# Embedding rows fetched by columns of 32 samples, with the field on the partition axis, instead of by tiles of 128 samples

**Profiler page.** The page is one execution under the profiler, slowest core; times in us unless marked ns, Lnnn a source line. Parts: engine busy times, 40 slices in busy tenths (PEclk is TensorE's granted clock), DMA queues, the critical chain, the costliest instruction groups (busy, mean ns, idle before and its releaser), DMA issues.

```text
span 264.7 us, 3671 instructions
## 1 busy us (share of the span) xinstructions
PE 232.7 (88%) x1292; PEld 197.2 (75%) x1292; DVE 182.0 (69%) x210; ACT 164.2 (62%) x239; POOL 126.2 (48%) x118
## 2 busy tenths in 40 slices
PE   1898956967698999999899999998999999779996
PEld 1877653644386878898687889877788998669994
DVE  3486956697885789767779986678988669552200
ACT  5927514354549889624888963487898157789122
POOL 4778777887877787877778885000000000000000
PEclk9997967799779999999999999999999999999999
DMA  6996014222201332221033222002311100000000
GB/s 186 308 374 183 6 23 67 42 38 39 32 5 13 65 47 36 38 37 9 6 56 58 36 40 36 6 0 41 61 25 33 30 16 1 0 2 1 2 0 0
DMA packets 19559, 13.23 MB, mean 50 GB/s; under 512 B 13867, under 2 KB 18379, under 8 KB 19332
## 3 DMA queue, kind: packets, MB, share of 16 engines
q1 hardware_dynamic: 15892, 12.05, 18.5%
q0 software_dynamic: 3648, 0.94, 4.2%
HBM read 10.35 MB, written 2.62 MB: 49 GB/s over the span
## 4 chain that ended last, share of the span: by engine, by line
PE 64%; DVE 15%; ACT 13%; issue 5%; DMA 1%; SPq 0%; DVEq 0%; ACTq 0%
PE gz_ps L489 13%; PE x_ps L460 8%; ACT gram_sb L689 7%; PE x_ps L461 7%; PE x_ps L462 7%; PE sel_ps L441 6%; DVE prod_lo L869 4%; ACT prod_hi L689 3%; PE gz_ps L579 3%; PE gz_ps L479 3%; DVE gram_sb L989 2%; DVE prod L893 2%; PE gz_ps L481 2%; PE gz_ps L480 2%; PE t_ps L424 2%
## 5 line engine op out<-in xcount | busy, mean ns | idle before, releaser
L378 POOL DMA_INDIRECT emb<-tbl_dram,ids_sb x114 | 126.0, 1105 | 37.2 <-issue 34.5
L869 DVE TENSOR_TENSOR prod_lo<-prod,prod_hi 128x1024 fp32r<-128x1024 f32 x48 | 58.6, 1220 | 20.8 <-ACT prod_hi L689 20.8
L689 ACT ACTIVATE prod_hi<-prod 128x1024 fp32r<-128x1024 f32 x64 | 60.4, 948 | 19.5 <-DVE prod L893 17.9
L893 DVE TENSOR_TENSOR prod<-sel_ps,base_sb 128x1024 f32<-128x1024 f32 x48 | 58.5, 1221 | 10.2 <-PE sel_ps L441 8.7
L460 PE MATMUL x_ps<-prod_hi,w_hi 128*128 128x512 f32 x96 | 40.2, 419 | 7.0 <-DVE prod_lo L869 5.4
L689 ACT ACTIVATE gram_sb<-gz_ps 128x320 f32<-128x320 f32 x64 | 42.7, 775 | 4.5 <-PE gz_ps L481 4.4
L461 PE MATMUL x_ps<-prod_lo,w_hi 128*128 128x512 f32 x96 | 39.0, 406 | 0.0
L489 PEld LDWEIGHTS gz_ps<-gram_sb,w_sb 128*128 128x128 f32 x312 | 37.1, 192 | 2.4 <-ACT gram_sb L689 1.4
L462 PE MATMUL x_ps<-prod_hi,w_lo 128*128 128x512 f32 x96 | 38.8, 404 | 0.0
L489 PE MATMUL gz_ps<-gram_sb,w_sb 128*128 128x128 f32 x312 | 37.7, 276 | 0.1
L441 PE MATMUL sel_ps<-embT,sel_r 79*128 79x512 f32 x96 | 32.7, 424 | 2.5 <-DVE prod L893 2.5
(11 more groups left out here) (125 smaller groups left out, 299.8 us busy)
## 6 DMA issues: line engine op xcount, KB each, us to landing
e_dram<-emb_split SPq DMA_DIRECT2D x64, 40.0 KB
e_diag<-e_dram SPq DMA_DIRECT2D x128, 20.0 KB
w_sb<-w_dram SPq DMA_DIRECT2D x1, 2496.0 KB, 14.6
emb<-tbl_dram,ids_sb POOLq DMA_INDIRECT x114, 2.7
wt_sb<-wt_dram SPq DMA_DIRECT2D x2, 512.0 KB
gram_sb<-tables_a_dram SPq DMA_DIRECT2D x1, 640.0 KB, 4.2
gram_sb<-tables_b_dram SPq DMA_DIRECT2D x1, 640.0 KB, 6.5
prod<-w0a_dram SPq DMA_DIRECT2D x1, 448.0 KB, 7.1
```

The source lines that it names most:

```text
L378: pool.indirect_dma_start(emb[:, tile, f * D:(f + 1) * D], None, tables[f], bass.IndirectOffsetOnAxis(ap=ids_sb[:, tile * F + f:tile * F + ...
L689: return nc.scalar.activation(o, i, ACT.Copy)
L869: return nc.vector.tensor_tensor(o, whole, hi, ALU.subtract)
L893: nc.vector.tensor_tensor(prod[:, s, :, :], sel_ps[s % 2][:, :, :], base, ALU.mult).then_inc(mult_done, 1)
```

**Old kernel.**

| | before |
|---|---|
| median of 3 runs | 266.83 us (263.94 to 269.09) |
| profiled execution: time, span | 266.45 us, 264.7 us |
| TensorE (PE) busy | 232.7 us, 88% |
| VectorE (DVE) busy | 182.0 us, 69% |
| ScalarE (ACT) busy | 164.2 us, 62% |
| GpSimd (POOL) busy | 126.2 us, 48% |
| chain that ended last | PE 64%, DVE 15%, ACT 13%, issue 5% |
| DMA packets | 19559, 13867 of them under 512 B |

**Computes.**

```python
e = jnp.stack([tbl_0[ids[:, 0]], ..., tbl_38[ids[:, 38]]], axis=1)      # (512, 39, 16)
x, outs = e, []
for W in (W0, W1):                                                       # (128, 39*39), (128, 128*39)
    inter = (x[:, :, None, :] * e[:, None, :, :]).reshape(B, -1, D)      # all pairs, D = 16
    x = jnp.einsum('bid,hi->bhd', inter, W)                              # (512, 128, 16)
    outs.append(x.sum(axis=-1))
z = jnp.concatenate(outs, axis=-1)                                       # (512, 256)
h = jnp.concatenate([z, dense_ctx], axis=1)                              # dense_ctx (512, 16)
h = jnp.maximum(h @ W_top1 + b_top1, 0.0)                                # 512 wide
h = jnp.maximum(h @ W_top2 + b_top2, 0.0)                                # 256 wide
y = h @ W_top3
```

**Change tried.** 32 fields are now fetched by indirect DMA for all samples, and 7 (tables of 1,000 rows) by one-hot matmuls for all samples. One indirect DMA takes 4 samples x 32 fields (field on the partition) from the 32 tables laid end to end; 8 of them make a column, 128 the batch. A column goes to DRAM and comes back as `x_f`, field x (sample, dimension) (columns 0 to 2: the large fields are moved within SBUF), and is split there; nothing is transposed. The samples-on-partitions layout for the second layer is read back from DRAM. The work of all tiles is one list of steps; the places of `split_x`, `base_rows`, `transpose_x1` and `gram` in it are tables. The low part of the embeddings moves to partition 64, so that the selecting matmuls have 103 rows instead of 79.

```diff
+NS = 7
+NL = F - NS
+FIELDS_A = [f for f in range(F) if SIZES[f] == ROWS_A][0:NS]
+LOOKUPS = B * NL // P
+PER_COL = LOOKUPS // ALL
+LO = 64
+ROWS = LO + F
+BUFS = 3
+DIRECT = BUFS
+G_START = [14, 13, 12, 11]
+G_STEPS = [(0, 2), (2, 3), (3, 5), (5, 6), (6, 8), (8, 10), (10, 11), (11, 13), (13, 14), (14, 16)]
+G_LAST = [(0, 2), (2, 4), (4, 6), (6, 8), (8, 10)]
+SPLIT_AT = 10
+LATE_COLS = 6
+def base_step(k):
+    return STEPS * (k - 1) + (1 if k <= LATE_COLS else 0)
+def split_step(k):
+    return base_step(k) - (1 if k <= LATE_COLS else 2)
+BASE_AT = {base_step(k): k for k in range(1, ALL)}
+SPLIT_X_AT = {split_step(k): k for k in range(1, ALL)}
...
         @block.sync
+            def store_rows(k):
+                sp.wait_ge(looked_up[k], 16 * PER_COL)
+                sp.dma_start(bass.AP(rows_dram, k * CB * NL * D, [[D, P], [P * D, PER_COL], [1, D]]),
+                             rows_sb[:, k * PER_COL:(k + 1) * PER_COL, :]).then_inc(rows_stored[k], 16)
+            def load_x(k):
+                t, cols = k // COLS, slice(k * CB, (k + 1) * CB)
+                if k >= BUFS:
+                    sp.wait_ge(x_lo_done, k - BUFS + 1)
+                sp.wait_ge(small_stored[t], 16)
+                sp.dma_start(x_f[NL:F, k % BUFS, :].rearrange("f (s d) -> f s d", d=D),
+                             small_dram[cols, :, :].rearrange("s f d -> f s d")).then_inc(x_small_in[k % BUFS], 16)
+                if k >= DIRECT:
+                    sp.wait_ge(rows_stored[k], 16)
+                    sp.dma_start(x_f[0:NL, k % BUFS, :].rearrange("f (s d) -> f s d", d=D),
+                                 rows_dram[cols, :, :].rearrange("s f d -> f s d")).then_inc(x_in[k % BUFS], 16)
...
+            for t in range(TILES):
+                k = COLS * (t + 1)
+                store_emb(t)
+                diagonals(t, 0)
+                diagonals(t, 1)
+                if t < TILES - 1:
+                    store_rows(k + 1)
+                    load_x(k + 1)
+                diagonals(t, 2)
+                diagonals(t, 3)
+                if t < TILES - 1:
+                    store_rows(k + 2)
+                    load_x(k + 2)
+                    store_rows(k + 3)
+                    load_x(k + 3)
+                    load_emb(t + 1)
...
         @block.gpsimd
-            for t in range(TILES):
-                look_up(t)
+            pool.wait_ge(index_ready, 1)
+            for i in range(LOOKUPS):
+                pool.indirect_dma_start(
+                    rows_sb[:, i, :], None, tables,
+                    bass.IndirectOffsetOnAxis(ap=index_sb[:, i:i + 1], axis=0),
+                ).then_inc(looked_up[i // PER_COL], 16)
...
         @block.tensor
-                if first:
-                    for q in range(4):
-                        transpose_emb(tile, q)
+            for n in range(END):
+                k, s = divmod(n, STEPS)
+                if n in BASE_AT:
+                    base_rows(BASE_AT[n])
+                if n + 3 < END:
+                    partners(n + 3)
+                if s > 0:
+                    main(n)
+                for i in grams(n):
+                    gram(i)
+                if layer2_at(n):
+                    layer2(*layer2_at(n))
+                if s == 0:
+                    main(n)
+                if n in TURN_AT:
+                    transpose_x1(TURN_AT[n])
...
         @block.scalar
+            def split_x(k):
+                if k >= 2:
+                    act.wait_ge(sel_done, STEPS * (k - 1))
+                if k < DIRECT:
+                    act.wait_ge(looked_up[k], 16 * PER_COL)
+                    if k > 0:
+                        act.wait_ge(rows_lo_done, k)
+                    copy(rows_hi[:, :, :], rows_sb[:, k * PER_COL:(k + 1) * PER_COL, :]).then_inc(rows_hi_done, 1)
+                    act.wait_ge(rows_hi_done, k + 1)
+                    to = embT[0:NL, k % 2, :].rearrange("f (l j d) -> f l j d", j=PER, d=D)
+                    for j in range(PER):
+                        copy(to[:, :, j, :], rows_hi[j * NL:(j + 1) * NL, :, :].bitcast(F32))
+                    act.wait_ge(x_small_in[k % BUFS], 16 * (k // BUFS + 1))
+                    copy(embT[NL:F, k % 2, :], x_f[NL:F, k % BUFS, :]).then_inc(x_hi_done, 1)
+                else:
+                    act.wait_ge(x_small_in[k % BUFS], 16 * (k // BUFS + 1))
+                    act.wait_ge(x_in[k % BUFS], 16 * (k // BUFS))
+                    copy(embT[0:F, k % 2, :], x_f[:, k % BUFS, :]).then_inc(x_hi_done, 1)
...
+            for n in range(END):
+                k, s = divmod(n, STEPS)
+                if n + 1 < END:
+                    products_hi(n + 1)
+                if n in SPLIT_X_AT:
+                    split_x(SPLIT_X_AT[n])
```

More of the change, by code:

```diff
@@ L19 @@
 COLS = P // CB
+ALL = TILES * COLS
 NG, GB = 4, 8
@@ L32 @@
          12500, 1000, 1000, 125000, 125000, 1000, 1250, 125000, 12500, 12500]
[L33 to L46, removed]
+ROWS_A, SPAN_A = 1000, 8
+KEYS_A = ROWS_A // SPAN_A
+NS = 7
+NL = F - NS
+FIELDS_A = [f for f in range(F) if SIZES[f] == ROWS_A][0:NS]
+ORDER = [f for f in range(F) if f not in FIELDS_A] + FIELDS_A
+WA = SPAN_A * D
+LOOKUPS = B * NL // P
+PER_COL = LOOKUPS // ALL
 LAST = STEPS - 1
@@ L87, in pair_tables @@
     return partner, left
[L90 to L94, removed]
-    return uses
[L98 to L114, removed]
@@ L117 @@
[L117 to L140, removed]
@@ new lines, with t_uses, t_count, grams @@
+SPLIT_X_AT = {split_step(k): k for k in range(1, ALL)}
+TURN_AT = {STEPS * (k + 1) + (1 if k + 2 <= LATE_COLS else 0): k for k in range(ALL)}
+def t_uses():
+    uses = [("base", 0)]
+    for n in range(END + 1):
+        if n in BASE_AT:
+            uses.append(("base", BASE_AT[n]))
+        if n in TURN_AT:
+            uses.append(("xT", TURN_AT[n]))
+    return uses
+T_USES = t_uses()
+def t_count(use):
+    return T_USES.index(use) + 1
+def grams(n):
+    for t in range(TILES):
+        i = n - t * SLOTS - G_START[t]
+        pattern = G_STEPS if t < TILES - 1 else G_LAST
+        if 0 <= i < len(pattern):
+            return [t * SLOTS + g for g in range(*pattern[i])]
+    return []
@@ new lines, in layer2_at, with z_tile, build @@
+def layer2_at(n):
+    for t in range(TILES - 1):
+        i = n - t * SLOTS - G_START[t] - len(G_STEPS)
+        if 0 <= i < Z_STEPS:
+            return t, i * F // Z_STEPS, (i + 1) * F // Z_STEPS
+    return None
+def z_tile(n):
+    for t in range(TILES - 1):
+        if n == t * SLOTS + G_START[t] + len(G_STEPS) + Z_STEPS:
+            return t
+    return None
+def build(nc, small_ids, ids, first_rows, keys, tables_a, marks, dense3, sel, ident, w0a, w0b, w1, wt1, wt1d3, wt2, wt3, b1,
+          b2, tables, out):
@@ L217, in build @@
         prod_lo_flat = prod_lo[:, :, :, :].rearrange("p s a n -> p (s a n)")
[L218 to L221, removed]
+        hot = [prod_lo_flat[0:KEYS_A, i * NS * P:(i + 1) * NS * P] for i in range(3)] + [x1T_hi_flat[0:KEYS_A, 0:NS * P]]
+        apart = base_sb[0:KEYS_A, :, :].rearrange("p a n -> p (a n)")[:, 0:NS * P]
         w0a_sb = prod[:, 0, :, :].rearrange("p a n -> p (a n)")[:, 0:(CHUNKS + 1) * H]
@@ new lines, in load_emb, with store_emb @@
+            def load_emb(t):
+                for k in range(t * COLS, (t + 1) * COLS):
+                    sp.wait_ge(rows_stored[k], 16)
+                if t > 0:
+                    sp.wait_ge(emb_lo_done, 2 * t)
+                sp.dma_start(emb_rows[:, :], rows_dram[t * P:(t + 1) * P, :, :].rearrange("s f d -> s (f d)")
+                             ).then_inc(emb_in, 16)
+            def store_emb(t):
+                sp.wait_ge(emb_lo_done, 2 * (t + 1))
+                sp.dma_start(e_dram[t * P:(t + 1) * P, :, :], emb_split[:, :, :]).then_inc(emb_stored, 16)
@@ new lines, in diagonals @@
+            def diagonals(t, c):
+                sp.wait_ge(emb_stored, 16 * (t + 1))
+                if t == 0:
+                    sp.wait_ge(diag_zero, c + 1)
+                else:
+                    sp.wait_ge(g_done, (t - 1) * SLOTS + NG * (c + 1))
+                for k in range(GB):
+                    rows = e_dram[t * P + c * CB:t * P + (c + 1) * CB, :, :].rearrange("(g k) d f -> k d g f", k=GB)
+                    sp.dma_start(e_diag[c][k * D:(k + 1) * D, k, :, :].bitcast(F32), rows[k, :, :, :]
+                                 ).then_inc(diag_in[c], 16)
@@ L343, in _ @@
             sp.dma_start(b2_sb[:, :], b2).then_inc(tower_in, 16)
[L345 to L362, removed]
-            for t in range(TILES):
-                diagonals(t)
+            for t in range(TILES):
+                k = COLS * (t + 1)
[13 more added lines that the diff above has]
+                    load_emb(t + 1)
+                if t < TILES - 2:
+                    store_rows(k + 4)
+                    load_x(k + 4)
             sp.wait_ge(y_done, 1)
@@ L388, in selector @@
             def selector(c):
[L389 to L399, removed]
```

(148 more changed lines are left out.)

712 lines of the change are left out of this document (282 added, 430 removed).

**Effect.** Run time went up by 3.9%.

The changed kernel took 275.31 us (median of 4 runs, 274.79 to 276.22); the kernel before, beside it, 265.6 us. The ratio is 1.039, 95% interval 1.031 to 1.048: it is slower. The profiled execution of the changed kernel has a span of 273.9 us, the one of before 264.7 us.

A forecast was written before the change was run, and what follows sets the result against it. Lookups, now feeding every column, were taken to bound the kernel: last landing near 187 us, column 15 there at 195, steps ending near 222, plus a tail of about 36 us: 258; predicted 257 us, range 245 to 268.

The forecast's parts named there:

- The start: First tile, before the steps: column 0 needs 8 lookups and not 21, so steps begin near 31 us, 10 us earlier.
- The lookups' rate: GpSimd's lookups: one every 1.40 us, 128 of them 180 us, begun near 4 us, the last landing near 187 us.
- the way from the last lookups to the end of the steps: After the lookups: packets 3.2 us each way, issue about 8 us, column 15 there at 195, ten steps 27 us, end near 222.
- The slower way that the forecast named: Small packets both ways stretch lookups to 1.55 us each: last column 19 us later, about 276 us; slower by over 2%: 0.14.
- the tail: After the steps: with six groups of second-layer work left and not eight, it takes about 36 us.
- The engines' own pace: Engines alone: a column in about 10.9 us, steps ending near 206; bound of about 244 us if GpSimd ran faster.

**Why the prediction was wrong.**

The forecast was 257 us, faster by over 2%; measured were 275.3 us, slower by 3.9%. In short: it gave SyncE's loads of the diagonals no time and no order, neither as what stands ahead of the next columns' data nor as what TensorE waits for.

**The start: right, the gain too small.** It said that column 0 needs 8 lookups and not 21 and that the steps would begin 10 us earlier. They began 16 us earlier, at 25.4 us and not 41.5 us, and column 0 was done at 42.4 us and not 54.3 us: 11.9 us gained.

**The lookups' rate: right, and not what decides.** 128 lookups at 1.42 us each were issued from 3.9 to 184.6 us, as forecast. The forecast let them set the end of the steps. But with half of the lookups left out from column 5 on the kernel took 275.9 us, the same time. As the pace of columns 5 to 15 the lookups are refuted; in the first tile the chain that ended last does run through them, up to 57.4 us.

**The step that failed: the way from the last lookups to the end of the steps, "with issue about 8 us: column 15 is there at 195", and ten steps of 27 us behind it.** It priced that way as the packets' time and two issues, as if SyncE were free and nothing else had to come. The packets were even cheaper than priced: 2.3 us out and 2.4 us in, not 3.2 us each way. But SyncE works in order, and the store and load of the next tile's second column stood behind the store of a tile's split embeddings and 16 loads of its diagonals, those of the third and fourth behind 32. For column 13 the last lookup was issued at 161.2 us; its store was issued at 182.6 us and its data used at 187.8 us, where the forecast's sum gives about 172 us (161.2 and 2.6 to land, and 8). Column 15's data landed at 201.1 us, and even these 6 us were not what counted: ScalarE, held up by the stalls before, took them only at 207.2 us, and then TensorE stood 4.5 us for the last tile's diagonals, for which the forecast has no term at all. The last W0 matmul began at 241.8 us. The slower way that the forecast named (small packets that stretch the lookups to 1.55 us) has a time, 276 us, that happens to be near the measured one, but the lookups were not stretched.

**Why it is slower: the main cause.** The change moved the split of the embeddings for the second layer from 15 steps (10 in the first tile) ahead of the first second-layer matmul that needs it to 4, 3, 2 and 1 steps ahead in tiles 0 to 3, while the way behind it stayed long: 3.0 to 4.6 us of store, 7.3 to 8.7 us for 16 load issues, and again as much for the other 16. Two things hang on the end of that chain, TensorE's second-layer matmuls and, new with the change, the next columns' data in the same in-order queue. Both stall, and as every engine works in order, the products behind them stall too. 21.6 us are lost between column 0 and column 15, more than the 11.9 us gained at the start; 18.2 of them lie behind column 4, at the stalls of tiles 1 to 3. That this is the cause is shown by a run that leaves everything else alone and makes the split 2 steps (first tile) and 4 steps (the others) earlier: 261.4 us, 14 us less, and 14.8 of the 18.2 us are back. With no diagonals at all after the first tile the kernel took 260.0 us, and 16.7 of them are back. With the columns' data ahead of the diagonals it took 273.2 us, since TensorE then stood 7.3 us and twice 4.7 us for the diagonals: except in tile 1, where the order was enough, what lacks is lead, the time between the split and those who wait for what follows from it. The stall of the first tile (columns 3 and 4, 30.3 us against 23.3 before the change) is in every run; it hangs on the first five columns' lookups and SyncE's transfers behind them, and no run shows what it would be without them.

**What the forecast comes to without these stalls.** With the earlier split column 15's data landed at 197.7 us and ScalarE took them at 198.3 us, against 195 in the forecast, and the time, 261.4 us, lies within its range. That is luck in part: the end of the steps was put too early (222 us; the last W0 matmul began at 227.6 us) and the tail too long (36 us; 32.1 us behind that matmul). The tail did not get shorter by the change either: 32.6 us before, 32.1 us after.

**The clock is a part of it, and a consequence.** In the stretches with a stall the granted clock was 0.83 to 0.94, between its two levels of 1.2 and 2.4 GHz on average; with the earlier split it was 1.00 in the same stretches from 100 us on. The same 1,184 matmul instructions were busy for 226.3 us in the changed kernel and 217.2 us with the earlier split. How much of these 9.1 us of busy time is on the path no run shows, as none took the clock's part apart. The Trainium skill, "TensorE: Matmul & The Clock Gate", section "HAM oscillation — how this bites in real kernels", says that a TensorE that has to wait for a DMA between two stretches of work starts the next one at the lower clock. The trace agrees: before 231.3 us TensorE stood idle for 4.5 us, and the second-layer matmuls behind it took 0.47 us each, against 0.31 us for the same in the median.

**The engines' own pace: 1 us a column too quick.** The forecast said that without other limits a column would take 10.9 us and the kernel 244 us. It set out from 11.4 us a column before the change, read from the partner matmuls, which run three steps ahead and end at 222.4 us; by the last W0 matmuls it was 11.9 us. And of the 11.7 us that TensorE waited before the transposes, 3.5 us lie before the steps begin, and so belong to the start. With the stalls of tiles 1 to 3 away, columns 5 to 15 took (226.2 - 95.7) / 11 = 11.9 us each, the same as before the change ((232.1 - 54.3) / 15 = 11.9 us), so that the missing transposes bought nothing here that can be seen. VectorE's busy time went up from 182.0 to 187.8 us; whether that is what took the gain back, no run shows.

**What to carry to other kernels.**

- When data that are needed soon are put in a queue that works in order, add up all that stands ahead of them there, waits included. A queue whose 32 loads a tile were harmless while nothing waited for them cost some 15 us once they had a few steps of lead and the next columns stood behind them.
- When a step is moved in a software pipeline, count the steps between each producer and its consumer before and after, and hold the duration of the whole chain between them against them. Here 1 to 4 steps of about 3 us stood against 17 us from the split to the next column's use, and an earlier split brought 14 us back.
- If two consumers hang on one late chain, putting one ahead mostly moves the wait to the other (here it helped in one tile of four, 2 us in all); start the chain earlier.

**What the runs showed of the hardware.**

- What SyncE needs to issue a DMA is not set by its size: for the same source and the same 64 runs of 320 bytes the median was 426 ns with the target in SBUF and 594 ns with the target in DRAM. Nor does the target alone set it: the kernel before loaded the same 20 KB to SBUF, to every eighth partition, at 589 ns.
- 3 times as many packets in the hardware queue (49,008 against 15,892; of all the kernel's packets 47,928 are under 512 bytes, 13,867 before) took 23.3% of the 16 engines' time against 18.5%, and did not slow the lookups: 1.42 against 1.40 us each. A column's 1,024 packets of 64 bytes landed 2.3 us (store) and 2.4 us (load) after the issue, at the median. The Trainium skill, "DMA: Bandwidth & Descriptors", section "Anatomy of one DMA — SWDGE (gpsimd) path", written for GpSimd's DMAs, puts the fixed part of one at about 2.0 us, mostly the receipt at the target memory; for these small transfers of SyncE's queue the trace agrees with the size of it (2.2 to 3.9 us for the load); what it is made of no run here shows. So the number of small packets was not what this layout cost: with the same packets and an earlier split the kernel took 261.4 us. The place in the queue was.
